# Small rows spread by TensorE, a reordered load queue, and transition matrices turned one pair later, in a four-layer graph network kernel

## The chip, the cores and the metric

The kernel runs on the eight cores of one Trainium2 chip. Each core works on its share of the graphs and nothing is exchanged. The metric is the device time of the slowest core, in microseconds (us).

## What is computed

The input is 128 graphs of 64 nodes with 512 features (`x`) and their weighted adjacency matrices (`adj`). Four layers follow; each adds its result to `x` and normalises the rows. Everything is fp32. The change touches the first:

```
Xw = X @ Wv + bv
e  = leaky_relu(sj + si + ab)      # sj = Xw @ aw[:512], si = Xw @ aw[512:]
alpha = A * exp(e)
transition = alpha / (sum(alpha) + 1e-12)
H = sum over k of (transition^k X) @ Wk[k] + bk[k]      # k = 0, 1, 2
x = layernorm(x + relu(H))
```

The second is a graph convolution of three steps (`W1` to `W3`, `b1` to `b3`), the third an attention with the adjacency as mask (`Wq`, `Wk`, `Wv`, with biases), the fourth a node gate from scores (`Wqk`, `Wv`).

## The kernel before

A core has 16 graphs, worked on as 8 pairs; a pair fills the 128 partitions. The layers run one behind the other, and within a layer the pairs overlap. The order of each engine's instructions is written out by hand; the engines meet through semaphores, and every queue is served in order.

**Products.** An fp32 matrix product is done in three passes: each operand is split into a high part, converted by ScalarE (L765), and a low part, the difference, computed by VectorE (`low`, L1004) or for some weights by POOL (L355). `rows_times` (L409 to L418) multiplies a pair's features by a 512x512 matrix in four chunks of three matmuls, `mix` (L420 to L424) multiplies by a 128x128 transition in three matmuls. A few fp32 matmuls without the split are left (L469, L474, L567).

**Layer 1.** `hop2`, `hop1` and `hop0` multiply x by `Wk[2]`, `Wk[1]` and `Wk[0]`. `hop2` is done in two halves, the second of which also has two columns of edge scores. `mix_hop1` adds transition times the hop-2 product to hop 1, `mix_hop0` adds transition times that to hop 0. Edge scores need the weights `Wv @ aw`, which VectorE computes once: eight multiply-and-sum instructions `edge_weight` (L1135 to L1139) from a row vector `aw` copied to all partitions (`aw_all`) and Wv as loaded (`raw2`); they then take `bv @ aw + ab` (L1157 to L1162). For each pair `edge_columns` (L1045) takes the scores from the bank, TensorE spreads one of them over the rows (`edge_broadcast`, L463), `transition` (L1054 to L1073) adds, takes the leaky relu, has ScalarE take the exponential, multiplies by the adjacency and scales into `blocks`, TensorE turns `blocks` (`turn_trans`, L471), and ScalarE and VectorE split the result (`trans_high`, `trans_low`). `hop_bias` and `hop_sum` (L1075 to L1084) close the pair.

**The order around the change.** TensorE's start is L498 to L510, its loop over pairs L511 to L529. In iteration p the loop mixes pair p, does the three hop products of pair p+2 and at its end turns the transition of pair p+2, which waits for VectorE's `transition(p+2)` of the same iteration:

```
mix_hop1(p)
hop2(p + 2)
mix_hop0(p)
hop1(p + 2)
edge_broadcast(p + 2)
hop0(p + 2)
turn_trans(p + 2)
```

VectorE's order is L1141 to L1200, ScalarE's L807 to L846.

**The loads.** All loads are issued by SyncE, in the order of L286 to L328: xT0, hop 2, hop 1, xT1, two broadcasts of halves of `aw`, Wv, hop 0, xT2, `bv`, `ab`, the adjacency, x0, five bias broadcasts (three of hop, `b3`, `bv2`), xT3, the turned adjacency, x1, then behind waits for split weights the GCN biases and weights and the rest of x. A matrix has four loads of 256 KB, one for each chunk. A broadcast reads one 2 KB row and writes it to all 128 partitions, 256 KB. xT has two buffers, so `load_xT(p)` (L278) waits for the low part of pair p−2.

**Biases.** VectorE adds the three hop biases into one (`add_bias`, L1090). Both calls (L1166, L1170) wait for all five bias broadcasts, which share one semaphore; the first stands ahead of `trans_low(0)`.

## Time and profile before

| | |
|---|---|
| runs of the kernel | 329.02, 327.86, 327.95 us; median 327.95 us |
| profiled execution, slowest core (core 2) | span 327.2 us |
| all cores in that execution | 315.2 to 327.2 us |
| TensorE matmuls | 302.4 us busy (92% of the span) |
| VectorE / ScalarE / POOL | 70% / 39% / 25% |
| HBM read | 20.45 MB, mean 70 GB/s moved |

The profiled execution has only its span, from the first to the last instruction of its slowest core; what lies around it shows in the 0.75 us between it and the median. The busy share of an engine is an average over stages: TensorE is at 50 to 90% in the first 41 us and above 95% nearly everywhere behind. The DMA engines are busy above 70% in the first 57 us and little afterwards.

### The profile page before, as it was taken

Reading aid. Unit: us, or ns where it says so; the run is one execution under the profiler, and the core shown is the slowest. Engines: PE = TensorE matmul, PEld = TensorE weight load, DVE = VectorE, ACT = ScalarE, POOL = GpSimd, SP = SyncE. Lnnn points to the kernel's source line nnn. Section 1 sums busy time; section 2 is a strip of 40 time slices with the busy share of each in tenths; the row PEclk is TensorE's granted clock in tenths of the full one; section 3 lists DMA queues with packets and bytes.
Section 4 is the critical chain, followed back from the end, with each engine's and each line's share of the span. In section 5 each row is a group of like instructions: output and inputs, shape, how many; then the busy total and the mean of one; then the engine's idle time right before and its main releaser. Section 6 shows DMA issues by size and latency. Waiting matters only on the chain.

```text
span 327.2 us, 4790 instructions; the slowest of 8 cores (315.2 to 327.2 us)
## 1 busy us (share of the span) xinstructions
PE 302.4 (92%) x1668; PEld 260.2 (80%) x1668; DVE 229.0 (70%) x641; ACT 126.4 (39%) x264; POOL 81.4 (25%) x89
## 2 busy tenths in 40 slices
PE   7859589999998999998999999999999999999990
PEld 6746487888787788886887888889898999999990
DVE  3667358586856856678879533477977888789885
ACT  4511112523342445543553223554433434445533
POOL 3012001012103300792446001642310404031111
PEclk9796959999999999999999999999999999999998
DMA  7987898013030030040330400000000000000113
GB/s 193 213 287 188 168 265 260 27 39 98 24 107 2 2 126 2 0 128 2 125 123 13 128 0 0 2 0 2 1 1 2 0 2 0 3 0 2 64 65 128
DMA packets 14135, 22.85 MB, mean 70 GB/s; under 512 B 2592, under 2 KB 3360, under 8 KB 14112
## 3 DMA queue, kind: packets, MB, share of 16 engines
q1 hardware_dynamic: 14112, 22.55, 24.2%
q8 instruction: 13, 0.21, 0.3%
q14 instruction: 10, 0.08, 0.1%
HBM read 20.45 MB, written 2.10 MB: 69 GB/s over the span
## 4 chain that ended last, share of the span: by engine, by line
PE 71%; DVE 11%; SPq 7%; DMA 5%; issue 3%; ACT 3%; DVEq 0%
PE bank L416 42%; PE bank L423 9%; PE bank L601 7%; DMA bias_v<-in_L_gnn_Wv_b_dram 5%; PE bank L406 5%; SPq L273 4%; PE bank L576 3%; DVE blocks L1012 3%; PE bank L624 2%; DVE bias_hop L1105 1%; ACT xs L779 1%; SPq L302 1%; ACT nodes L765 1%; DVE featT L1004 1%; DVE bank L1077 1%
## 5 line engine op out<-in xcount | busy, mean ns | idle before, releaser
L1004 DVE TENSOR_TENSOR nodes<-bank,nodes 128x512 fp32r<-128x512 f32 x48 | 33.2, 691 | 44.7 <-ACT nodes L765 44.5
L765 ACT ACTIVATE nodes<-bank 128x512 fp32r<-128x512 f32 x48 | 28.7, 598 | 85.2 <-PE bank L416 74.8
L416 PE MATMUL bank<-w_hop_edge_gcn,featT 128*128 128x256 f32 (+3 forms) x300 | 54.4, 336 | 2.2 <-DVE w_hop_edge_gcn L1004 2.2
L416 PE MATMUL bank<-w_hop_q_v_qk,featT 128*128 128x320 f32 (+1 forms) x288 | 55.8, 343 | 0.0
L416 PEld LDWEIGHTS bank<-w_hop_edge_gcn,featT 128*128 128x128 f32 x300 | 47.8, 207 | 8.4 <-ACT w_hop_edge_gcn L765 2.3
L416 PEld LDWEIGHTS bank<-w_hop_q_v_qk,featT 128*128 128x128 f32 x288 | 46.6, 189 | 4.4
L416 PE MATMUL bank<-w_gcn_v,featT 128*128 128x512 f32 x192 | 47.7, 397 | 0.0
L360 POOL TENSOR_TENSOR cols<-cols 128x1 f32<-128x1 f32 x32 | 18.1, 565 | 110.5 <-DVE cols L1024 110.5
L416 PEld LDWEIGHTS bank<-w_gcn_v,featT 128*128 128x128 f32 x192 | 35.6, 188 | 8.1
L779 ACT ACTIVATE xs<-xs,cols 128x512 f32<-128x512 f32 (+1 forms) x32 | 25.3, 804 | 19.2 <-DVE cols L1029 19.2
L416 PE MATMUL bank<-w_hop_k,featT 128*128 128x512 f32 x96 | 27.5, 435 | 4.3 <-ACT w_hop_k L765 4.2
L416 PEld LDWEIGHTS bank<-w_hop_k,featT 128*128 128x128 f32 x96 | 18.7, 205 | 9.4 <-ACT w_hop_k L765 4.4
L423 PE MATMUL bank<-nodes,blocksT 128*128 128x512 f32 x72 | 21.3, 414 | 4.9 <-DVE blocksT L1004 4.9
L416 PE MATMUL bank<-w_gcn_m,featT 128*128 128x512 f32 x96 | 24.1, 400 | 0.0
L601 PE MATMUL bank<-featT,w_gcn_m 128*128 128x256 f32 x192 | 23.9, 282 | 0.0
L601 PEld LDWEIGHTS bank<-featT,w_gcn_m 128*128 128x128 f32 x192 | 23.6, 188 | 0.5
L1017 DVE BATCH_NORM_STATS2 cols<-xs 128x6 f32<-128x512 f32 x32 | 22.2, 693 | 0.9
L423 PE MATMUL bank<-nodes,adjT 128*128 128x512 f32 x72 | 22.4, 420 | 0.0
L416 PEld LDWEIGHTS bank<-w_gcn_m,featT 128*128 128x128 f32 x96 | 18.0, 188 | 4.6 <-ACT featT L856 0.2
L423 PEld LDWEIGHTS bank<-nodes,blocksT 128*128 128x128 f32 x72 | 12.5, 193 | 6.9 <-issue 5.0
L355 POOL TENSOR_TENSOR w_gcn_m<-raw,w_gcn_m 128x512 fp32r<-128x512 f32 x4 | 5.2, 1289 | 50.2 <-ACT w_gcn_m L765 50.2
L1004 DVE TENSOR_TENSOR featT<-bank,featT 128x512 fp32r<-128x512 f32 x24 | 16.3, 682 | 1.3 <-ACT featT L765 1.3
(132 smaller groups left out, 463.8 us busy)
## 6 DMA issues: line engine op xcount, KB each, us to landing
raw<-in_L_gnn_Wk_dram SPq DMA_DIRECT2D x12, 256.0 KB, 7.0
raw<-in_L_gnn_W_dram SPq DMA_DIRECT2D x12, 256.0 KB, 9.2
xT_raw<-in_xT_dram SPq DMA_DIRECT2D x8, 256.0 KB, 4.7
xs<-in_x_dram SPq DMA_DIRECT2D x8, 256.0 KB, 4.9
out_dram<-xs SPq DMA_DIRECT2D x7, 256.0 KB, 2.0
raw<-in_L_gnn_Wv_dram SPq DMA_DIRECT2D x4, 256.0 KB, 12.4
raw<-in_L_gnn_Wq_w_dram SPq DMA_DIRECT2D x4, 256.0 KB, 3.6
raw<-in_L_gnn_Wk_w_dram SPq DMA_DIRECT2D x4, 256.0 KB, 3.9
```

The source lines that it names most:

```text
L273: sp.dma_start(raw[r][:, c, :], rows[:, c, :]).then_inc(s_raw[r][c], 16)
L360: nc.gpsimd.tensor_tensor(rstd[layer][p], var_eps[layer][p], minus_half, ALU.pow) \
L406: last = nc.tensor.transpose(dst[:, c * P:(c + 1) * P], src[:, c * P:(c + 1) * P], ident[:])
L416: last = mm(dst, featT[:, p % IN_FLIGHT, a, c, :], w[:, b, c, cols], start=c == 0 and i == 0, stop=stop and c == C - 1 and i == 2)
L423: last = mm(dst, mT[:, a, :], y[:, b, :], start=start and i == 0, stop=i == 2)
L576: last = mm(b, w_q2[:, a, o, c * P:(c + 1) * P], w_k2[:, h, o, :], start=o == 0 and i == 0, stop=o == C - 1 and i == 2)
L601: last = mm(dst, w_m2[:, a, d, j * P:(j + 1) * P], featT[:, two, b, d, :], start=d == 0 and i == 0, stop=d == C - 1 and i == 2)
L765: return nc.scalar.activation(dst, src, ACT.Copy)
L779: nc.scalar.activation(xs[:, p, part], xs[:, p, part], ACT.Identity, bias=shift[layer][p], scale=rstd[layer][p]).then_inc(s_norm[layer], 1)
L1004: ve.tensor_tensor(dst, src, high.bitcast(F32), ALU.subtract).then_inc(done, 1)
L1012: last = ve.tensor_scalar(dst[g, g], src[g, :], scale[g, :], None, ALU.mult)
L1017: ve.bn_stats(stats[l][p], xs[:, p, :]).then_inc(s_stats[l], 1)
```

## The change

- The row vectors of layer 1 (`aw`, `bv`, `ab`, the three rows of `bk`) are loaded as rows, on one or three partitions, in four small DMAs right behind hop 2, into tiles that are filled with other things later. `broadcast_rows` on TensorE spreads the two halves of `aw` and the sum of the three bias rows over all partitions by a matmul with ones as the stationary operand. VectorE reads `aw` from the banks; ScalarE copies the bias (`bias_hop_out`). The edge constant is computed on one partition and spread by a matmul of one column (`broadcast_const`).
- xT1 is loaded ahead of hop 1; the adjacency follows hop 0; x1 to x3, xT4 and xT5 and the GCN weights come earlier; `b3` and `bv2` later.
- In the start, ScalarE and VectorE put xT1 and y2 of pair 0 ahead of the split of hop 1, and the edge weights and the edge columns of pair 0 ahead of the low parts of hop 0. The edge scores stand inside `hop0(0)`, `edge_broadcast(1)` ahead of the loop.
- `turn_trans(p)` for p of 2 and above moves from the end of iteration p−2 to iteration p−1 behind `hop2(p+1)`, the last one into `support(0)`; its split moves with it.
- Three semaphores of `transition` become one.

The diff, without the semaphore names, with "..." for context left out:

```diff
@@ -70,8 +70,6 @@
     raw.append(sb("raw2", [P, C, D], stack=early))
-    aw_all = sb("aw_all", [P, 2, D], stack=early)
-    bv_all = sb("bv_all", [P, D], stack=early)
 slot4 = sb("w_gcn2_v2", [P, 2, C, D], F32R)
@@ -81,8 +79,8 @@
-bias_hops = [sb("bias_hop1", [P, D]), sb("bias_hop2", [P, D])]
-rw_partial = bias_hops[0]
+aw_rows = sb("aw_rows", [P, 2, D])
+rw_partial = aw_rows[:, 0, :]
 edge_raw = sb("edge_raw", [P, C, 2])
@@ -108,6 +106,8 @@
+hop_rows, bv_row, aw_row = bias_gcn3[0:GCN_STEPS, :], bias_v2[0:1, :], aw_rows[0:1]
+
 work = sb("work", [P, PAIRS, N])
@@ -126,7 +126,8 @@
-edge_const, minus_half, pad, ab_all, sums, const2 = col(), col(), col(), col(), col(3), col()
+edge_const, minus_half, pad, edge_one, sums, const2 = col(), col(), col(), col(), col(3), col()
+edge_one, sum_one = edge_one[0:1, :], sums[0:1, :]
 bq_col, bk_col, kb_col = col(C), col(C), col(C)
@@ -147,6 +148,8 @@
+aw_ps, bias_hop_ps, edge_const_ps = bank[6:8], bank[5], bank[4][:, 0:1]
+
 support_ps, feat_ps, setup_ps = [bank[1], bank[7]], [bank[6], bank[0], bank[2], bank[4]], [bank[3], bank[5]]
@@ -228,6 +232,7 @@
+AW_ROWS, BIAS_ROWS, CONST_ROW = 2, 3, 4
 ROW_WEIGHTS, CONST2 = range(2)
@@ -285,36 +290,40 @@
     load(HOP2)
+    for dst, rows in ((aw_row, aw0.rearrange("(a n) b -> b a n", a=2)), (bv_row, row(bv0)), (edge_one, row(ab0)),
+                      (hop_rows, bk0)):
+        sp.dma_start(dst, rows).then_inc(s["rows_loaded"], 16)
+    load_xT(1)
     load(HOP1)
-    load_xT(1)
-    for i in range(2):
-        sp.dma_start(aw_all[:, i, :], aw0[i * D:(i + 1) * D].rearrange("n b -> b n").broadcast_to([P, D])) \
-            .then_inc(s["edge_vec_loaded"], 16)
     load(EDGE)
     load(HOP0)
+    sp.dma_start(adj_nat[:], adj).then_inc(s["adj_loaded"], 16)
     load_xT(2)
-    sp.dma_start(bv_all[:], row(bv0).broadcast_to([P, D])).then_inc(s["edge_const_loaded"], 16)
-    sp.dma_start(ab_all, row(ab0).broadcast_to([P, 1])).then_inc(s["edge_const_loaded"], 16)
-    sp.dma_start(adj_nat[:], adj).then_inc(s["adj_loaded"], 16)
     load_x(0)
-    for dst, b in ((bias_hop[:], bk0[0]), (bias_hops[0][:], bk0[1]), (bias_hops[1][:], bk0[2]),
-                   (bias_gcn3[:], b3), (bias_v2[:], bv2)):
-        sp.dma_start(dst, row(b).broadcast_to([P, D])).then_inc(s["bias_loaded"], 16)
     load_xT(3)
+    load_x(1)
     sp.dma_start(adj_turned_raw[:], adj_turned).then_inc(s["adjT_loaded"], 16)
-    load_x(1)
+    wait_split(sp, HOP1)
+    load(GCN1)
+    load_x(2)
+    load_xT(4)
+    load(GCN2)
+    load_x(3)
+    load_xT(5)
+
     wait_split(sp, HOP0)
...
         sp.dma_start(dst[:], row(b).broadcast_to([P, D])).then_inc(s["gcn_bias_loaded"], 16)
-    wait_split(sp, HOP1)
-    load(GCN1)
-    load(GCN2)
+    sp.wait_ge(s["edge_weights"], 1)
+    sp.wait_ge(s["bias_hop"], 1)
+    for dst, b in ((bias_gcn3, b3), (bias_v2, bv2)):
+        sp.dma_start(dst[:], row(b).broadcast_to([P, D])).then_inc(s["bias_loaded"], 16)
     for dst, b in ((bq_col, bq2), (bk_col, bk2)):
...
     sp.dma_start(qk3_raw[:], Wqk3T.rearrange("(c p) n -> p c n", p=P)).then_inc(s["qk3_loaded"], 16)
-    for p in range(2, PAIRS):
+    for p in range(4, PAIRS):
         load_x(p)
@@ -369,7 +378,7 @@
-    pool.wait_ge(s["bias_loaded"], 16 * 5)
+    pool.wait_ge(s["bias_loaded"], 16 * 2)
@@ -451,8 +460,23 @@
+        if p < 2:
+            pe.wait_ge(*((s["edge_const"], 1), (s["bias_hop"], 1))[p])
         wait(pe, s_sum[0], p - 1)
         rows_times(hop0_ps[p % 2], p, w_hop0, stop=False, before_chunk=before_chunk)
+
+    def broadcast_rows():
+
+        pe.wait_ge(s["rows_loaded"], 16 * 4)
+        pe.wait_ge(s["small_ready"], 1)
+        for a in range(2):
+            mm(aw_ps[a], ones[0:1, :], aw_row[:, a, :], start=True, stop=True).then_inc(s["rows_mm"], 1)
+        mm(bias_hop_ps, ones[0:GCN_STEPS, :], hop_rows, start=True, stop=True).then_inc(s["rows_mm"], 1)
+
+    def broadcast_const():
+
+        pe.wait_ge(s["edge_one"], 1)
+        mm(edge_const_ps, ones[0:1, :], edge_one, start=True, stop=True).then_inc(s["rows_mm"], 1)
@@ -499,23 +523,28 @@
         nc.tensor.transpose(trans0T_ps, ident[:], ident[:])
+    def hop0_chunk(c):
+
+        if c == HALF:
+            edge_scores()
+        wait_split(pe, HOP0, c)
+
     hop2(0, before_chunk=lambda c: wait_split(pe, HOP2, c))
+    broadcast_rows()
+    hop2_part(1, 0)
+    broadcast_const()
     hop1(0, before_chunk=lambda c: wait_split(pe, HOP1, c))
     hop1(1)
-    hop2_part(1, 0)
-    hop0(0, before_chunk=lambda c: wait_split(pe, HOP0, c))
-    edge_scores()
-    pe.wait_ge(s["small_ready"], 1)
-    hop0(1, before_chunk=lambda c: edge_broadcast(0) if c == 1 else None)
-    hop2_part(1, 1, before_chunk=lambda c: turn_trans(0) if c == HALF else None).then_inc(s["hop2_mm"], 1)
+    hop0(0, before_chunk=hop0_chunk)
+    edge_broadcast(0)
+    hop2_part(1, 1).then_inc(s["hop2_mm"], 1)
+    hop0(1, before_chunk=lambda c: turn_trans(0) if c == C - 1 else None)
+    edge_broadcast(1)
     for p in range(PAIRS - 2):
         mix_hop1(p)
-        if p == 0:
-            hop2_part(2, 0)
-            edge_broadcast(1)
-            hop2_part(2, 1).then_inc(s["hop2_mm"], 1)
-        else:
-            hop2(p + 2)
+        hop2(p + 2)
+        if p > 0:
+            turn_trans(p + 1)
         if p + 3 == PAIRS:
@@ -526,10 +555,9 @@
         hop0(p + 2)
-        turn_trans(p + 2)
-
-
-    def support(k):
+
+
+    def support(k, before_chunk=None):
         pe.wait_ge(s["feat_hi"], k + 1)
@@ -538,8 +566,8 @@
             wait_split(pe, (GCN1, GCN2, GCN3)[slot_step(k)])
-        rows_times(support_ps[k % 2], slot_pair(k), (w_gcn1, w_gcn2, w_gcn3)[slot_step(k)]) \
-            .then_inc(s["support_mm"], 1)
+        rows_times(support_ps[k % 2], slot_pair(k), (w_gcn1, w_gcn2, w_gcn3)[slot_step(k)],
+                   before_chunk=before_chunk).then_inc(s["support_mm"], 1)
@@ -687,7 +715,7 @@
     mix_hop1(PAIRS - 2)
-    support(0)
+    support(0, before_chunk=lambda c: turn_trans(PAIRS - 1) if c == HALF else None)
     mix_hop0(PAIRS - 2)
@@ -804,25 +832,32 @@
+    def bias_hop_out():
+        act.wait_ge(s["rows_mm"], BIAS_ROWS)
+        copy(bias_hop[:], bias_hop_ps).then_inc(s["bias_hop"], 1)
+
     x0T_high(0)
...
         high_chunk(HOP2, c)
-    for c in range(C):
-        high_chunk(HOP1, c)
     x0T_high(1)
...
     for c in range(C):
+        high_chunk(HOP1, c)
+    bias_hop_out()
+    for c in range(C):
         high_chunk(HOP0, c)
+    edge_exp(0)
+    y2_high(1)
     x0T_high(2)
-    edge_exp(0)
     trans_high(0)
-    y2_high(1)
     act.wait_ge(s["edge_weights"], 1)
...
         y2_high(p + 2)
+        if p > 0:
+            trans_high(p + 1)
         if p + 3 < PAIRS:
@@ -843,7 +878,6 @@
             high_chunk(m, c)
-        trans_high(p + 2)
@@ -907,6 +941,7 @@
     y1_high(PAIRS - 2)
+    trans_high(PAIRS - 1)
     node_high(0)
@@ -1063,16 +1098,17 @@
         ve.tensor_tensor_reduce(out=e, in0=e, in1=adj_nat[:, p, :], scale=1.0, scalar=0.0,
-                                op0=ALU.mult, op1=ALU.add, accum_out=rowsum0[p]).then_inc(s["alpha0"], 1)
-        dve.wait_ge(s["alpha0"], p + 1)
-        ve.tensor_scalar(rowsum0[p], rowsum0[p], ROWSUM_EPS, None, ALU.add).then_inc(s["den0"], 1)
-        dve.wait_ge(s["den0"], p + 1)
-        ve.reciprocal(inv0[p], rowsum0[p]).then_inc(s["inv0"], 1)
-        dve.wait_ge(s["inv0"], p + 1)
+                                op0=ALU.mult, op1=ALU.add, accum_out=rowsum0[p]).then_inc(s["row0"], 1)
+        dve.wait_ge(s["row0"], 3 * p + 1)
+        ve.tensor_scalar(rowsum0[p], rowsum0[p], ROWSUM_EPS, None, ALU.add).then_inc(s["row0"], 1)
+        dve.wait_ge(s["row0"], 3 * p + 2)
+        ve.reciprocal(inv0[p], rowsum0[p]).then_inc(s["row0"], 1)
+        dve.wait_ge(s["row0"], 3 * p + 3)
         wait(dve, s["trans0T_mm"], p - 1)
...
     def hop_bias(p):
+        dve.wait_ge(s["bias_hop"], 1)
         dve.wait_ge(s["hop_mm"], p + 1)
@@ -1086,11 +1122,6 @@
             q // IN_FLIGHT * GROUP_SLOTS + q % IN_FLIGHT + 1, s["feat_lo"])
-
-    def add_bias(b):
-
-        dve.wait_ge(s["bias_loaded"], 16 * 5)
-        link(ve.tensor_tensor(bias_hop[:], bias_hop[:], b[:], ALU.add))
@@ -1135,39 +1166,43 @@
         for a in range(2):
-            link(ve.tensor_tensor_reduce(out=junk, in0=raw[2][:, c, :], in1=aw_all[:, a, :], scale=1.0, scalar=0.0,
+            link(ve.tensor_tensor_reduce(out=junk, in0=raw[2][:, c, :], in1=aw_ps[a], scale=1.0, scalar=0.0,
                                          op0=ALU.mult, op1=ALU.add, accum_out=edge_raw[:, c, a:a + 1]))
+
+    def edge_constant():
+
+        dve.wait_ge(s["rows_loaded"], 16 * 4)
+        for a in range(2):
+            link(ve.tensor_tensor_reduce(out=junk[0:1, :], in0=bv_row, in1=aw_row[:, a, :], scale=1.0, scalar=0.0,
+                                         op0=ALU.mult, op1=ALU.add, accum_out=sum_one[:, 1 + a:2 + a]))
+        link(ve.tensor_tensor(sum_one[:, 1:2], sum_one[:, 1:2], sum_one[:, 2:3], ALU.add))
+        ve.tensor_tensor(edge_one, edge_one, sum_one[:, 1:2], ALU.add).then_inc(s["edge_one"], 1)
...
         low_chunk(HOP2, c)
+    x0T_low(1)
+    y2_low(0)
+    edge_constant()
     for c in range(C):
         low_chunk(HOP1, c)
-    x0T_low(1)
-    y2_low(0)
-    dve.wait_ge(s["edge_vec_loaded"], 16 * 2)
+    dve.wait_ge(s["rows_mm"], CONST_ROW)
+    ve.tensor_copy(edge_const, edge_const_ps).then_inc(s["edge_const"], 1)
+    dve.wait_ge(s["rows_mm"], AW_ROWS)
     for c in range(C):
...
         .then_inc(s["edge_weights"], 1)
+    dve.wait_ge(s["edge_const"], 1)
+    edge_columns(0)
     for c in range(HALF, C):
         low_chunk(HOP0, c)
-
-    dve.wait_ge(s["edge_const_loaded"], 16 * 2)
-    for a in range(2):
-        link(ve.tensor_tensor_reduce(out=junk, in0=bv_all[:], in1=aw_all[:, a, :], scale=1.0, scalar=0.0,
-                                     op0=ALU.mult, op1=ALU.add, accum_out=sums[:, 1 + a:2 + a]))
-    link(ve.tensor_tensor(edge_const, sums[:, 1:2], sums[:, 2:3], ALU.add))
-    link(ve.tensor_tensor(edge_const, edge_const, ab_all, ALU.add))
-    edge_columns(0)
-    x0T_low(2)
     transition(0)
-    add_bias(bias_hops[0])
-    trans_low(0)
     y2_low(1)
     edge_columns(1)
-    add_bias(bias_hops[1])
+    trans_low(0)
+    x0T_low(2)
     for p in range(PAIRS - 2):
@@ -1176,6 +1211,8 @@
         edge_columns(p + 2)
+        if p > 0:
+            trans_low(p + 1)
         hop_bias(p)
@@ -1191,7 +1228,6 @@
             x1T_low(1)
-        trans_low(p + 2)
         if p == 1:
@@ -1324,6 +1360,7 @@
     y1_low(PAIRS - 2)
+    trans_low(PAIRS - 1)
     node_low(0)
```

## Rows read from the trace of the kernel before

**Rows 1.** The view of the cores: span and mean granted clock.
```profile
core 2: 327.2 us, clock 0.970
...
core 3: 319.8 us, clock 0.980
```

**Rows 2.** TensorE's timeline, core 2: start, us, operation, count, idle before.
```profile
10.29 3.37 PE L416 MATMUL bank<-w_hop_edge_gcn,featT 128*128 128x256 f32 x15 [0.33 <-DVE w_hop_edge_gcn L1004]
...
25.05 6.08 PE L416 MATMUL bank<-w_hop_k,featT 128*128 128x512 f32 x12 [4.20 <-ACT w_hop_k L765]
...
30.96 1.40 PE L416 MATMUL bank<-w_hop_edge_gcn,featT 128*128 128x2 f32 x12
...
41.89 1.62 PE L423 MATMUL bank<-nodes,blocksT 128*128 128x512 f32 x3 [4.86 <-DVE blocksT L1004]
...
112.09 0.93 PE L423 MATMUL bank<-nodes,blocksT 128*128 128x512 f32 x3
```

**Rows 3.** TensorE's timeline, core 3.
```profile
38.78 0.93 PE L423 MATMUL bank<-nodes,blocksT 128*128 128x512 f32 x3 [1.81 <-DVE blocksT L1004]
...
50.25 0.93 PE L423 MATMUL bank<-nodes,blocksT 128*128 128x512 f32 x3
...
106.19 0.93 PE L423 MATMUL bank<-nodes,blocksT 128*128 128x512 f32 x3
```

**Rows 4.** Who waited for whom, TensorE, core 2: us in total, times, longest.
```profile
PE bank L423 <- DVE blocksT L1004: 4.9, 1, 4.9
...
PE bank L416 <- ACT w_hop_k L765: 4.2, 1, 4.2
...
PE bank L474 <- DVE blocks L1012: 3.0, 5, 1.3
```

**Rows 5.** The chain of waits, core 2: start, us, what.
```profile
23.37 17.22 DMA bias_v<-in_L_gnn_Wv_b_dram
...
49.38 2.80 PE bank L416 x12
...
57.07 2.88 PE bank L416 x24
...
67.11 0.81 PE bank L423 x3
```

**Rows 6.** Stretches of core 2: length, busy us (count) of each engine, clock, DMA.
```profile
25.00:28.00 3.00, 2.87 (x6) 1.66 (x6) 2.90 (x7) 1.22 (x2) 1.60 (x1) 0.50 0.36 124
...
67.00:77.90 10.90, 10.57 (x59) 8.82 (x58) 8.60 (x24) 3.48 (x7) 1.85 (x2) 1.00 0.20 60
...
88.80:100.60 11.80, 10.49 (x58) 8.76 (x58) 8.19 (x22) 4.00 (x8) 3.07 (x3) 1.00 0.28 89
```

**Rows 7.** DMA issues of the page: KB each, us to landing.
```profile
cols<-in_L_gnn_ab_dram SPq DMA_DIRECT2D x1, 0.5 KB, 12.0
```

**Rows 8.** TensorE's timeline, core 2, fp32 matmul of the third layer.
```profile
174.76 1.02 PE L567 MATMUL bank<-bias_hop,ones 128*128 128x512 f32 x2
```

**Rows 9.** VectorE's timeline, core 2.
```profile
23.09 0.69 DVE L1138 CUSTOM_DVE_ANT_0 rw_row<-raw,aw_all 128x512 f32<-128x512 f32 x1
...
23.82 1.63 DVE L1138 CUSTOM_DVE_ANT_0 rw_row<-raw,aw_all 128x512 f32<-128x512 f32 x1
...
62.17 0.69 DVE L1083 SCALAR_TENSOR_TENSOR xs<-bank,xs 128x512 f32<-128x512 f32 x1
...
142.00 0.68 DVE L1215 SCALAR_TENSOR_TENSOR featT<-bank,featT 128x512 fp32r<-128x512 f32 x1
...
143.20 4.89 DVE L1105 TENSOR_SCALAR bias_hop<-raw,cols 128x512 f32<-128x512 f32 x1
```

**Rows 10.** POOL's timeline, core 2.
```profile
141.49 1.31 POOL L377 TENSOR_TENSOR xs<-xs,bias_gcn 128x512 f32<-128x512 f32 x1
...
142.75 5.05 POOL L355 TENSOR_TENSOR w_hop_q_v_qk<-raw,w_hop_q_v_qk 128x512 fp32r<-128x512 f32 x4
```

**Rows 11.** TensorE's timeline, core 7.
```profile
11.07 3.35 PE L416 MATMUL bank<-w_hop_edge_gcn,featT 128*128 128x256 f32 x15 [1.82 <-DVE w_hop_edge_gcn L1004]
```

More of the change, by code:

```diff
@@ L183, in build @@
         names = """
-            edge_vec_loaded edge_const_loaded bias_loaded col_loaded qk3_loaded adj_loaded out_stored
+            rows_loaded bias_loaded col_loaded qk3_loaded adj_loaded out_stored
             pool_const w_hi w_lo_dve w_lo_pool dve_setup small_ready edge_weights
+            rows_mm bias_hop edge_one edge_const
             set_mm set_hi set_out row_weights bq_loaded qk3_hi qk3_lo key_bias
             x0T_hi x0T_lo hop2_mm y2_hi y2_lo s_mm diag0 edge_i edge_bc_mm edge_sum edge_lrelu edge_exp
-            alpha0 den0 inv0 trans0 trans0T_mm trans0T_hi trans0T_lo hop1_mm y1_hi y1_lo hop_mm hop_bias
+            row0 trans0 trans0T_mm trans0T_hi trans0T_lo hop1_mm y1_hi y1_lo hop_mm hop_bias
             gcn_bias_loaded adjT_loaded adjT_hi adjT_lo
```

## The prediction

> **What bounds the kernel now.** The view of the cores comes first: the profiled execution ends with core 2 at 327.2 us, while core 3, with the same program, ends at 319.8 [rows 1]. The time is that of the slowest core, so I ask where core 2 lost what core 3 did not. TensorE's timelines give three stretches, by two marks: the first use of a transition matrix (`mix_hop1(0)`, the first L423) and `mix_hop1(6)`. Core 2 [rows 2]: 41.89 before the first mark, 70.2 between them (112.09 − 41.89), 215.1 behind. Core 3 [rows 3]: 38.78, 67.4, 213.6. So the change must be read in the first two stretches; the third, two thirds of the span, is all but untouched and dense on TensorE.
>
> In stretch one, the waits of TensorE name 4.9 us for `blocksT` and 4.2 us for the hop-0 matrix [rows 4]. The chain of waits says what ended the first: the DMA of `bias_v`, issued at 23.37 and 17.22 us on its way [rows 5]. It held VectorE's `add_bias` (L1093), which waits for all five biases, and in VectorE's order the turned transition stands behind that add. It is a wait for a bias of the third layer. Both waits cost twice: after the 4.2 us idle the granted clock is 0.50 (1.2 instead of 2.4 GHz, [rows 6]) and the twelve matmuls of `hop0(0)` take 6.08 us [rows 2], against 2.80 for twelve of 512 columns at full clock [rows 5]; after the 4.9 us the first mix takes 1.62 for three matmuls, where core 3, out of a wait of 1.81, takes 0.93 [rows 2, 3].
>
> In stretch two the wait of `turn_trans` (L474) for `blocks` is 3.0 us over five times [rows 4]: at the end of each pair TensorE runs dry until VectorE has the pair's transition, though the mix that needs it comes a pair later. A pair takes 10.9 us, the fifth 11.8 [rows 6].
>
> **The change, part by part.**
> *Loads.* Removed ahead of the first transition: two `aw`, one `bv` and three hop-bias broadcasts of 256 KB each, and `ab`; `b3` and `bv2` move behind. Added: four small DMAs behind hop 2, four more issues on SyncE's queue. `ab` (0.5 KB), the one small load there is among these, landed 12.0 us after its issue [rows 7], behind everything queued ahead, so the queue is far ahead of the engines and four issues cost nothing. Hop 1 lands one 256 KB load later (xT1 is ahead), about 1 us, but will not be wanted before 14.2. Wv and hop 0 move up by two loads, some 2 us. SyncE now blocks on xT4 and xT5 until `x0T_low(2)` and `(3)`; behind stand GCN2, the GCN biases and `b3`, all wanted after 70 us: nothing.
>
> *New work in front*, on core 2. TensorE ends `hop2(0)` at 13.66 (10.29 + 3.37, [rows 2]), as before. Then three fp32 matmuls of 512 columns. L567, one of 512 and one of a single column, took 1.02 with the drain [rows 8]; so 0.85 to 1.0 each; 0.85 makes 2.6 us at full clock, 5.1 at half. I take 3.3, as that 3.37 for 15 short matmuls shows the clock half risen: 17.0. `hop2_part(1, 0)` 1.4 (half of the 2.88 of a whole hop 2, [rows 5]): 18.4. The chain that decides is VectorE's. y2 copy on ScalarE to 14.2; `y2_low` to 14.9; `edge_constant`, two products and two small sums, 1.9, to 16.8; four hop-1 lows of 0.65 to 19.4; a copy; eight products of 0.73, start to start (23.09 to 23.82, [rows 9]), 5.9, to 25.5; the split: edge weights at 25.8. TensorE has hop 1 of both pairs and two chunks of hop 0 till then (18.4 + 5.6 + 1.4 = 25.4), nearly dense. Then edge scores 1.4 [rows 2], edge columns 0.4, two hop-0 lows 1.3 that now stand behind them on VectorE (TensorE idle some 1.2), the last chunk 0.7, the broadcast 0.3, `hop2_part(1, 1)` 1.4, `hop0(1)` 2.8, a broadcast and `trans_low`: first mark at 34.7.
>
> *The port.* Some of the eight products took 1.63 instead of 0.69 while POOL split hop 0 [rows 9]. The new ones read `aw` from PSUM. The nearest rows: at 142.00, inside a POOL add of 141.49 to 142.80, a VectorE operation with one operand in a bank and one in SBUF took 0.68; at 143.20 one with SBUF operands alone, beside POOL, took 4.89 [rows 9, 10]. I take 0.69 for the products; the other end is two at 1.63, +1.9 us. The Trainium skill, "SBUF — State Buffer", section "SBUF: two separate sides", says that a VectorE instruction with two SBUF inputs and a GpSimd one that reads SBUF block each other; each new product has only one SBUF input, so by that rule too the 1.9 is saved.
>
> *Other cores and the clock.* Core 7 ends `hop2(0)` at 14.42 (11.07 + 3.35, [rows 11]), 0.8 behind core 2: 35.5. The stall of 1.2 us with thin edge-score matmuls ahead may cost a phase at half clock; core 2 lost 3.3 us so after 4.2 idle, core 3's 1.81 left it at full clock. I take 1.0 for the slowest of eight: first mark 36.5, bounds 34.7 and 40.5 (3.3 and 1.9 on top of 35.5, less 0.2 of overlap). For core 2 that is −5.4.
>
> *First pair.* Its 14.3 us (41.89 to 56.2, which is 67.11 less one pair) were 11.5 on core 3 (38.78 to 50.25, [rows 3]), which ran it at full clock. With no long idle ahead: −2.8.
>
> *The turn one pair later.* The matrix turned after `hop2(p+2)` is now one finished most of a pair earlier. At least the 3.0 us of waits go [rows 4]. At most the drain and the dependent starts around each turn go too. Dense, from the chain's pieces [rows 5]: 0.81 + 2.88 + 0.81 + 2.80 + 0.1 + 2.80 + 0.1 = 10.3 against 10.9 (three pairs), 11.8 (fifth), 11.5 (first, with 0.1 more in it) and 11.5 (sixth, of which two turns of x1, 0.8, stay): 1.8 + 1.5 + 1.1 + 0.4 = 4.8. What is late next? VectorE, which has `trans_low` (0.28) ahead of the hop bias now. `hop_sum` ended at 62.86 [rows 9], 2.9 behind the y2 matmuls (57.07 + 2.88); with 0.28 it is 3.2, while TensorE has 0.1 + 0.7 + 2.8 = 3.6 to do before `hop0(p+2)` asks for it. Covered, but just. Range 3.0 to 4.8; taken 4.8.
>
> *Stretch three.* On core 2 the 4.89 us beside POOL's four splits of 5.05 us [rows 9, 10] delayed TensorE by the 1.5 us between 215.1 and 213.6; core 3 escaped. A fraction of a microsecond decides which comes first. Taken −0.4, bounds −1.5 and 0.
>
> *Sum.* 327.2 − 5.4 − 2.8 − 4.8 − 0.4 = 313.8 us of span. The median of the runs shown, 327.95, lies 0.75 above the profiled span; I add that: **314.6 us** (rounded up). Own range: first mark 34.7 and 1.1 more in stretch three, 311.7; upward 4.0, 1.8 and 0.4 are the bounds, not all at once, 318.5.
>
> **Rivals.**
> *The front is given back* (0.13): half clock and port together bring the first mark to 40.5; 314.6 + 4.0 = 318.6. For: core 2 was twice at half clock in the front. Against: the DMA behind the long stall is gone.
> *The pair stays at 10.9* (0.08): another VectorE or ScalarE wait ends it and the turn brings nothing: 314.6 + 4.8 = 319.4. For: the slack of 0.4. Against: VectorE is busy 8.6 of 10.9 us [rows 6].
> *Slower* (0.03): `broadcast_rows` stands in TensorE's order ahead of all of hop 1 and waits for four small DMAs queued behind hop 2. If they take the 12.0 us of `ab` [rows 7], issued by 5.5, that is 17.5 instead of 13.7, and with half clock behind it some +6, 320.6; it decides from 29 us on, where 15.3 us more give 330. Against: hop 2, just ahead of them, was in use by 10.29. The Trainium skill, "DMA: Bandwidth & Descriptors", section "🎯 Rules for kernel authors", warns that transfers under 64 KB pay mostly overhead, and these are 4 bytes to 6 KB; by it the first step of this rival is possible, the second is not.
> *It does nothing* (0.03): the loads of x and of GCN weights, now earlier, take the room in the queue, and the first mark stays where it is; 327.
>
> **Chances.** Forecast 0.73. "Same" means within 0.5%, about what a measurement of this kernel can tell from no change. Faster: 0.73 + 0.13 + 0.08 = 0.94; same 0.03; slower 0.03. The range holds the forecast's own and the first two rivals: 310.5 to 319.5.
>
> **What would show it.** Right: L1093 and its wait gone; edge weights near 26; first mark at 34 to 37 on all cores, core 2 no outlier; pairs 10.3 apart with no wait at `turn_trans`; 213.6 or 215.1 behind the second mark; the products 0.69 throughout. Wrong: a wait at the row broadcasts; products of 1.63; granted clock 0.5 after 25 us; pairs near 10.9 with the wait moved to `hop0` or `mix_hop0`.

## The result and the profile after

Before 328.38 us (median of 4 runs on this chip), after **317.71 us** (317.53 to 318.58, 4 runs); ratio 0.9696, 95% interval 0.9667 to 0.9724, which is 10.0 us less (the medians differ by 10.7). Some executions fall into a slower state, in which one die has a lower granted clock, and medians, ratios and profiles here leave them out. Forecast were 314.6, range 310.5 to 319.5: the direction and the range held, the time came out 3.1 us above the forecast. The view of the cores, after:

```profile
core 0: 312.5 us, clock 0.977
core 1: 315.7 us, clock 0.967
core 2: 313.4 us, clock 0.978
core 3: 313.8 us, clock 0.979
core 4: 312.9 us, clock 0.978
core 5: 312.4 us, clock 0.978
core 6: 313.9 us, clock 0.985
core 7: 312.4 us, clock 0.978
```

The cores lay 12.0 us apart, now 3.3. The two marks of the prediction say where that comes from. In what follows "first mark" is the start of the first mix, "between" the time to `mix_hop1(6)`, "behind" the rest. After, first marks are at 36.3 to 39.8, **62.3 us lie between on every core**, and 213.6 to 213.9 behind. Before it was 33.9 to 41.9, 67.4 to 70.2, and 213.6 (215.1 on two cores). So the middle stretch gained 5 to 8 us on every core. In the front the latest core of before, core 2 at 41.9, is at 37.2, but the earliest, core 6 at 33.9, is at 38.0; the mean of the eight fell only from 38.1 to 37.3.

TensorE's timeline on core 1, the slowest, up to the first mark and then the first mix of the next five pairs:

```profile
10.15 3.54 PE L425 MATMUL bank<-w_hop_edge_gcn,featT 128*128 128x256 f32 x15 [0.29 <-DVE w_hop_edge_gcn L1039]
13.63 3.78 PE L473 MATMUL bank<-aw_rows,ones 1*128 1x512 f32 x4
17.20 1.91 PE L474 MATMUL bank<-bias_gcn,ones 3*128 3x512 f32 x2
19.04 2.93 PE L425 MATMUL bank<-w_hop_edge_gcn,featT 128*128 128x256 f32 x12
21.90 0.38 PE L479 MATMUL bank<-cols,ones 1*128 1x1 f32 x2
22.21 5.86 PE L425 MATMUL bank<-w_hop_q_v_qk,featT 128*128 128x512 f32 x24
27.91 1.56 PE L425 MATMUL bank<-w_hop_k,featT 128*128 128x512 f32 x6
29.31 1.39 PE L425 MATMUL bank<-w_hop_edge_gcn,featT 128*128 128x2 f32 x12
31.84 2.69 PE L425 MATMUL bank<-w_hop_k,featT 128*128 128x512 f32 x6 [1.14 <-issue]
...
39.79 0.93 PE L432 MATMUL bank<-nodes,blocksT 128*128 128x512 f32 x3
...
50.06 0.85 PE L432 MATMUL bank<-nodes,blocksT 128*128 128x512 f32 x3
...
60.24 0.85 PE L432 MATMUL bank<-nodes,blocksT 128*128 128x512 f32 x3
...
70.65 0.85 PE L432 MATMUL bank<-nodes,blocksT 128*128 128x512 f32 x3
...
80.84 0.85 PE L432 MATMUL bank<-nodes,blocksT 128*128 128x512 f32 x3
...
91.03 0.85 PE L432 MATMUL bank<-nodes,blocksT 128*128 128x512 f32 x3
```

Pairs now start 10.2 to 10.4 us apart and no wait stands in them; the 4.9, 4.2 and 3.0 us of [rows 4] are gone. What is left are TensorE's short waits, all of the front (columns: total, times, longest):

```profile
PE bank L425 <- DVE w_hop_edge_gcn L1039: 2.5, 4, 0.8
PE bank L525 <- POOL ident L353: 1.5, 1, 1.5
PE bank L425 <- issue: 1.1, 1, 1.1
```

The wait for `ident` is at the kernel's start; the "issue" is that at 31.84, TensorE waiting for the low parts of hop 0 behind the edge columns.

The front shows a loss that no list of waits names. The row matmuls (L473, L474) take 13.63 to 19.04, 5.4 us, and the half hop 2 behind them 2.9, without any idle time. The windows of core 1 (the stretch, its length, busy time of TensorE, weight load, VectorE, ScalarE, POOL; then granted clock, DMA share, GB/s) show it as clock:

```profile
11.00:14.00 3.00, 3.00 (x14) 2.78 (x14) 0.00 (x0) 0.27 (x1) 0.00 (x0) 0.50 1.04 234
14.00:17.00 3.00, 3.00 (x4) 1.12 (x4) 2.53 (x8) 2.40 (x5) 0.00 (x0) 0.50 0.99 352
17.00:20.00 3.00, 3.00 (x7) 1.29 (x6) 2.14 (x4) 0.85 (x2) 0.00 (x0) 0.50 1.04 324
20.00:23.00 3.00, 3.00 (x15) 2.64 (x14) 0.69 (x2) 1.82 (x4) 2.52 (x2) 0.69 1.07 356
```

TensorE is busy throughout, at 0.50 up to 20 us. VectorE pays for it: it copies the edge constant ahead of the products, and that comes out of the one-column matmul L479, which in TensorE's order stands behind all of this. VectorE's timeline, core 1:

```profile
22.31 0.16 DVE L1190 COPY cols<-bank 128x1 f32<-128x1 f32 x1 [3.17 <-PE bank L479]
22.44 0.69 DVE L1169 CUSTOM_DVE_ANT_0 rw_row<-raw,bank 128x512 f32<-128x512 f32 x1
...
28.49 0.17 DVE L1195 TENSOR_TENSOR w_hop_edge_gcn<-edge_raw,w_hop_edge_gcn 128x8 fp32r<-128x8 f32 x1
```

On the other seven cores L479 starts at 18.0 to 19.2 and the last product ends by 25.8.

### The profile page after: what moved, and what is told of

The parts are those of the page before. It is cut to its first block, busy times and chain, and to the rows that moved or that the text cites. A ratio compares the mean times of both kernels' runs of the same rounds, so it can differ in the third digit from the quotient of the medians.

```text
span 315.7 us, 4811 instructions; the slowest of 8 cores (312.4 to 315.7 us)
## 1 busy us (share of the span) xinstructions
PE 303.0 (96%) x1676; PEld 260.8 (83%) x1676; DVE 222.1 (70%) x640; ACT 125.6 (40%) x265; POOL 81.2 (26%) x89
## 4 chain that ended last, share of the span: by engine, by line
PE 93%; DMA 2%; DVE 2%; issue 1%; ACT 1%; SPq 1%
PE bank L425 60%; PE bank L432 11%; PE bank L629 7%; PE bank L415 6%; PE bank L604 3%; DMA raw<-in_L_gnn_Wk_dram 2%; PE bank L652 2%; PE bank L473 1%; PE bank L653 1%; PE bank L474 1%; PE bank L493 0%; DVE xs L1358 0%; ACT xs L807 0%; DVE cols L1052 0%; SPq L278 0%
## 5 line engine op out<-in xcount | busy, mean ns | idle before, releaser
L793 ACT ACTIVATE nodes<-bank 128x512 fp32r<-128x512 f32 x48 | 28.7, 598 | 91.5 <-PE bank L425 77.4
L425 PEld LDWEIGHTS bank<-w_hop_edge_gcn,featT 128*128 128x128 f32 x300 | 47.0, 205 | 9.7 <-issue 3.8
L425 PE MATMUL bank<-w_hop_k,featT 128*128 128x512 f32 x96 | 25.6, 415 | 1.1 <-issue 1.1
L425 PEld LDWEIGHTS bank<-w_hop_k,featT 128*128 128x128 f32 x96 | 17.9, 194 | 5.0 <-issue 1.2
L432 PE MATMUL bank<-nodes,blocksT 128*128 128x512 f32 x72 | 20.4, 401 | 0.0
L364 POOL TENSOR_TENSOR w_hop_q_v_qk<-raw,w_hop_q_v_qk 128x512 fp32r<-128x512 f32 x8 | 10.3, 1318 | 27.2 <-ACT w_hop_q_v_qk L793 27.2
```

The lines of the kernel that those rows point to most:

```text
L364: nc.gpsimd.tensor_tensor(w[:, L, c, 0:D], raw[r][:, c, :], w[:, H, c, 0:D].bitcast(F32), ALU.subtract) \
L425: last = mm(dst, featT[:, p % IN_FLIGHT, a, c, :], w[:, b, c, cols], start=c == 0 and i == 0, stop=stop and c == C - 1 and i == 2)
L432: last = mm(dst, mT[:, a, :], y[:, b, :], start=start and i == 0, stop=i == 2)
L793: return nc.scalar.activation(dst, src, ACT.Copy)
```

## The experiments

All runs in one table; the ratio is to the kernel before on the same chip, and the marks are those of the profiled execution, lowest and highest of the eight cores. The chips differ (before took 327.1 to 329.3 us on them), so runs are compared by ratio. The edits are cut to their core: "..." stands for lines left out, and the ends of some lines are left out too.

| run | us | ratio (95%) | first mark | between |
| --- | --- | --- | --- | --- |
| after | 317.71 | 0.9696 (0.9667–0.9724) | 36.3–39.8 | 62.3 |
| e1_turn | 323.8 | 0.9856 (0.9781–0.9931) | 33.7–43.6 | 62.5–66.0 |
| e2_bias | 325.26 | 0.9946 (0.9902–0.9989) | 31.6–40.5 | 68.0–72.1 |
| e3_both | 321.15 | 0.9802 (0.9762–0.9842) | 31.9–41.3 | 63.0–69.9 |
| e5_both_xt | 318.95 | 0.9728 (0.9669–0.9787) | 32.2–40.9 | 63.1 |
| e8_dma_back | 318.5 | 0.9725 (0.9664–0.9785) | 36.6–41.0 | 62.3 |
| e4_weights_first | 316.36 | 0.9654 (0.9615–0.9693) | 33.7–38.6 | 62.3 |
| e10_rows_alone | 315.13 | 0.9599 (0.9545–0.9653) | 34.0–36.7 | 62.3 |
| e7_filled | 313.92 | 0.9593 (0.9532–0.9654) | 32.6–36.2 | 62.3 |
| e6_rows_full | 313.32 | 0.9568 (0.9525–0.9612) | 33.8–35.5 | 62.3 |
| e9_full_and_filled | 313.26 | 0.9526 (0.9483–0.9568) | 32.5–34.7 | 62.3 |
| e11_weights_in_sbuf | 316.38 | 0.9632 (0.9569–0.9694) | 34.7–39.5 | 62.3 |

**The turn alone.** The kernel before with only the turn moved, on TensorE, ScalarE and VectorE alike:

```
                 else:
                     hop2(p + 2)
+                    turn_trans(p + 1)
...
                 hop0(p + 2)
-                turn_trans(p + 2)
```

> The kernel before with only the turn of the transition matrices one pair later. My theory: the turn is worth the same on every core, 67.4 to 62.3 us between the first mark and mix_hop1(6), so about 5 us off the time (323.3 us), with the first mark of the slowest core still near 40 to 42. Rival (VectorE bounds a pair, and the turn helped only together with the rest): the stretch stays at 66 us or more and the time above 327.

Measured 1.4% less, about 4.7 us (the interval gives 2.3 to 7.2), near the 5 of the theory; "between" fell to 62.5 to 66.0, and what is above 62.5 is in the first pair, 10.5 to 13.0 us (on core 0 in the third too). The first mark still differs by 10 us from core to core.

**The biases alone.** The kernel before with the three hop biases on a semaphore of their own:

```
-                dve.wait_ge(s["bias_loaded"], 16 * 5)
+                dve.wait_ge(s["hop_biases_loaded"], 16 * 3)
```

> The kernel before with the three hop biases on a semaphore of their own, so that the adds no longer wait for b3 and bv2; same loads in the same order. My theory: the wait for bias_v was most of the slowest core's lateness, so its first mark falls from 41.9 to 36 to 39, the first pair runs at full clock, and the time falls by 4 to 6 us (323.5 us). Rival (the load queue is full and something else in it is as late, hop 0 above all): the first mark of the slowest core stays at 40 or more and the time falls by less than 2 us.

Measured 0.5% less, 1.8 us: real, but small, and the rival's number, not the 4 to 6 of the theory. The slowest first mark is 40.5, by hop 0 and the half clock behind the wait for it. On other cores the mark is earlier, but the gain is lost again: core 5 has its first mark at 35.9 and 72.1 us "between", where ScalarE waits 4.63 us for xT of a later pair. Both together:

> The kernel before with both: the later turn and the biases' own semaphore; no rows spread by TensorE, no other order of loads. My theory: the two carry the whole gain, time 317 to 319 us, equal to the changed kernel's 317.7 within 1.5. Rival (spread rows and reordered loads carry some 3 us of their own): 320 us or more.

Measured 2.0% less, 6.5 us, the sum of the two and short of the 317 to 319 of the theory: something of the change is missing. "Between" is 63 on some cores and 68 to 70 on those with the earliest first marks. ScalarE's timeline, core 7 of this kernel:

```profile
54.73 0.63 ACT L766 ACTIVATE featT<-xT_raw 128x512 fp32r<-128x512 f32 x1 [6.50 <-DMA xT_raw<-in_xT_dram]
```

SyncE's issue of that load, the same core:

```profile
47.85 0.44 SPq L280 DMA_DIRECT2D xT_raw<-in_xT_dram  x1
```

The x of pair 4 is issued at 47.85, behind all the GCN loads, and ScalarE waits 6.50 us for it. An early core lost there what it had won, and the slowest core of this kernel, core 0, is such a one: first mark 36.6, 68.9 between. So the same kernel with two pairs of x ahead of each GCN matrix, close to where the change has them (there the first GCN matrix goes first):

```
+            load_x(2)
+            load_xT(4)
             load(GCN1)
+            load_x(3)
+            load_xT(5)
             load(GCN2)
...
-            for p in range(2, PAIRS):
+            for p in range(4, PAIRS):
```

> The kernel of e3 (later turn, biases on their own semaphore) with the loads of x2, xT4, x3 and xT5 ahead of the GCN weights they stood behind. My theory: in e3 the cores that were early at the first mark lost it again in the next stretch (63.0 to 69.9 us instead of 62.3) because xT4 was issued at 47.9 us behind 14 other loads; with it earlier the stretch is 62.3 to 63.5 on all cores, the slowest core is the one with the latest hop 0 (first mark 41), and the time falls from 321 to 319. Rival (it is the bytes in the queue and not the issue's place): the stretch still spreads up to 67 or more and the time stays at 321.

"Between" is 63.1 on all cores, and the ratio 0.9728. The marks show what the load order does; in the time the step from e3 (0.9802) is not clear of noise. With the turn, the biases and the order of x alone the kernel is some 1 us from the whole change, and the intervals overlap: that the spread rows and the rest of the new order of loads gain anything as the change has them is not shown. What stays is a late core, as before (core 0, TensorE):

```profile
24.20 0.92 PE L421 MATMUL bank<-w_hop_k,featT 128*128 128x512 f32 x3 [2.59 <-POOL w_hop_k L360]
25.88 1.62 PE L421 MATMUL bank<-w_hop_k,featT 128*128 128x512 f32 x3 [0.76 <-POOL w_hop_k L360]
28.14 2.90 PE L421 MATMUL bank<-w_hop_k,featT 128*128 128x512 f32 x6 [0.64 <-issue]
```

TensorE still waits for hop 0, and behind the waits runs at half clock (1.62 for three matmuls, 0.92 before).

**The loads.** The change with the two `aw` broadcasts and that of `bv` put back in their places in the queue, into tiles that nothing reads:

```
             load(HOP1)
+            for i in range(2):
+                sp.dma_start(aw_all[:, i, :], aw0[i * D:(i + 1) * D].rearrange("n b -> b n").broadcast_to([P, D])) \
+                    .then_inc(s["unused_loaded"], 16)
             load(EDGE)
             load(HOP0)
+            sp.dma_start(bv_all[:], row(bv0).broadcast_to([P, D])).then_inc(s["unused_loaded"], 16)
```

> The changed kernel with the two aw broadcasts and the bv broadcast of 256 KB put back into the queue at their old places, into tiles nobody reads. My theory: in the changed kernel the loads are ahead of the engines (hop 0 is split at 19.6 us and wanted at 27.9), so three more cost little: first mark within 1 us, time 317.7 to 319. Rival (the freed queue is what made the first mark even): hop 0 or Wv is late on some cores, first marks spread to 40 or more, and the time rises to 320 or above.

The first marks are 1.3 us later in the mean (38.6 against 37.3), the time 0.3% longer with overlapping intervals. In place of one core at 0.50 from 11 to 20 us three are, and these are the three at 40.8 to 41.0. Such cores have a mean clock of 0.967 or 0.968. In the three other executions of the change one, four and two cores have that clock, and they are its longest, so it happens without the loads too; the profiled execution of the change is among its luckier ones. That the three loads cost anything is not shown.

**The order on VectorE.** The copy of the edge constant behind the products, and hop 0's low parts ahead of the edge columns:

```
-            dve.wait_ge(s["rows_mm"], CONST_ROW)
-            ve.tensor_copy(edge_const, edge_const_ps).then_inc(s["edge_const"], 1)
             dve.wait_ge(s["rows_mm"], AW_ROWS)
             for c in range(C):
...
+            dve.wait_ge(s["rows_mm"], CONST_ROW)
+            ve.tensor_copy(edge_const, edge_const_ps).then_inc(s["edge_const"], 1)
+            for c in range(HALF, C):
+                low_chunk(HOP0, c)
             dve.wait_ge(s["edge_const"], 1)
             edge_columns(0)
-            for c in range(HALF, C):
-                low_chunk(HOP0, c)
```

> The changed kernel with VectorE's edge weights ahead of the copy of the edge constant, and its two hop-0 lows ahead of the edge columns. My theory: VectorE waited 3.2 us for TensorE's one-column matmul only because of the order, and TensorE 1.1 us for the hop-0 lows; then the edge weights are ready near 25.5 instead of 28.7 us, the wait is gone and the first mark comes 1.1 to 3 us earlier on every core: time 315.5 us. Rival (TensorE's own work ahead of hop 0, at half clock, is the bound, and the edge weights were ready in time): the first mark moves by less than 0.5 us and the time stays at 317.5.

From the end of the products to the first mark the cores take 10.8 to 12.2 us in the change; in this kernel five of them take 9.7. The mean first mark falls from 37.3 to 35.3. The slowest core, 7, is at 38.6 all the same, without idle time: at 0.50 from 9 to 23 us, its row matmuls take 5.4 us as above. Its edge weights are ready at 25.5, not at 28.7, but TensorE comes to them only at 30.95. So the time, 316.36 where 315.5 was expected, is not clear of the change's (0.9654 and 0.9696, overlapping intervals).

**The row matmuls on all partitions.** On top of the last edit, the tiles are zeroed by POOL (the loads of the rows wait for that) and all 128 rows go through the array, so that only the contraction's height differs:

```
-                    mm(aw_ps[a], ones[0:1, :], aw_row[:, a, :], start=True, stop=True)
+                    mm(aw_ps[a], ones[:], aw_rows[:, a, :], start=True, stop=True)
...
-                mm(bias_hop_ps, ones[0:GCN_STEPS, :], hop_rows, start=True, stop=True)
+                mm(bias_hop_ps, ones[:], bias_gcn3[:], start=True, stop=True)
```

> The kernel of e4 with the three row matmuls done with all 128 partitions (the rows' tiles are zeroed first) instead of one or three; same columns, same count. My theory: the granted clock fell to 0.5 right behind the row matmuls on a core that had entered them at 1.0, because matmuls on one partition do not hold the clock; with 128 it stays, hop 2 of pair 1 takes 1.6 instead of 2.2 to 2.9 us, and first marks fall by about 1 us: 315.5 us. Rival (the clock falls from the idle time between the chunks of hop 2, whatever the row matmuls are): no change, 316.4.

and the same edit on the change alone:

> The changed kernel with its row matmuls on all 128 partitions and nothing else. Theory (the half clock behind thin matmuls is the main loss of the front, the order on VectorE the smaller one): the slowest first mark falls from 39.8 to 36 to 37, and the time from 317.7 to 314.5 to 315.5. Rival (the order on VectorE, whose wait for the one-column matmul of the edge constant held the edge weights, is the larger): the marks stay near 37 to 38 and the time is 316 or more.

Measured 313.32 (0.9568 where e4 has 0.9654) and 315.13 (0.9599 where the change has 0.9696); the intervals are apart in both pairs. The theory of e10 held: slowest first mark 36.7, time within its band. e6 gained more than its theory had. TensorE on core 1 of e10, to be laid beside core 1 of the change:

```profile
13.48 2.77 PE L476 MATMUL bank<-aw_rows,ones 128*128 128x512 f32 x4
16.08 1.02 PE L477 MATMUL bank<-bias_gcn,ones 128*128 128x512 f32 x2
16.54 1.99 PE L428 MATMUL bank<-w_hop_edge_gcn,featT 128*128 128x256 f32 x12
18.45 0.38 PE L482 MATMUL bank<-cols,ones 1*128 1x1 f32 x2
```

and its windows:

```profile
11.00:14.00 3.00, 3.00 (x14) 2.81 (x14) 0.00 (x0) 0.29 (x1) 0.00 (x0) 0.50 1.00 280
14.00:17.00 3.00, 3.00 (x7) 1.20 (x6) 2.56 (x8) 2.38 (x5) 0.00 (x0) 0.79 1.03 344
17.00:20.00 3.00, 3.00 (x20) 2.66 (x19) 2.97 (x8) 2.79 (x5) 1.66 (x1) 1.00 1.02 311
```

Both cores start the rows within 0.15 us of each other, both with 0.50 behind them. With one and three rows the clock stays at 0.50 and L479 comes at 21.90; with 128 it rises and the same matmul comes at 18.45, 3.45 earlier. The first mark is 3.47 earlier (36.32 against 39.79). On all eight cores the window from 17 to 20 us has 0.50 to 0.68 in the change and 1.00 in e10, and 1.00 too in before, which has no row matmuls: in the change cores that had the full clock lose it behind the thin matmuls. Core 6 of the change:

```profile
14.00:17.00 3.00, 3.00 (x7) 1.17 (x6) 2.10 (x6) 2.67 (x5) 0.00 (x0) 1.00 1.01 327
17.00:20.00 3.00, 3.00 (x16) 2.76 (x16) 2.74 (x8) 2.62 (x5) 1.69 (x1) 0.64 1.01 374
```

e10 also tells what the order on VectorE is worth once the rows are full. Its TensorE still has the 1.14 us idle on every core; on four cores the clock stays full behind it and the first mark comes 9.5 us after the products, on the other four it falls to 0.50 to 0.66 in the window from 29 to 32 us and they take 11.0 to 11.5. In e6 all eight take 9.7.

**The gaps ahead of them.** On top of e4, three transposes that nothing reads ahead of chunks 1 to 3 of the first hop 2, where TensorE waits for split weights:

```
+                if c > 0:
+                    for _ in range(3):
+                        nc.tensor.transpose(trans0T_ps, ident[:], ident[:])
```

> The kernel of e4 with three transposes nobody reads put ahead of each of the last three chunks of hop 2, where TensorE waits for loads. My theory as rival to e6's: it is the idle time between the chunks that costs the clock; filled, no core is at 0.5 from 9 to 25 us, the slowest first mark falls from 38.6 to 35 or 36, and the time to 314. Rival (of e6): the fall comes behind the row matmuls all the same, and the transposes cost up to 1 us: 316.4 to 317.5.

and with the row edit as well, the best version:

> Theory: what is left in the front is TensorE at half clock, lost in two places, at the row matmuls (mended by 128 partitions) and in the gaps between the chunks of the first hop 2 (mended by unread transposes). With both on top of the edit that puts the edge weights first, the granted clock from 11 to 25 us is 0.9 or more on all cores, the first marks lie within 1.5 us of each other at 33 to 34.5, 62.3 us stand behind them, and the time is 311 to 312.5 us. Rival: the gaps and the row matmuls cost the same microseconds once; then it is 313 to 314, as with either edit alone.

e7 has 313.92, near the 314 of its theory; the slowest first mark is 36.2, and cores 1 and 2 are still at 0.50 from 11 to 14 us. It also has the counter-example to the thin matmuls: cores 0 and 6 run them at full clock and keep it. On core 0 they start at 11.92 us, and its windows are:

```profile
14.00:17.00 3.00, 3.00 (x18) 2.11 (x17) 2.93 (x8) 1.29 (x3) 0.00 (x0) 1.00 0.93 300
17.00:20.00 3.00, 3.00 (x15) 2.42 (x14) 2.90 (x8) 2.32 (x4) 1.78 (x2) 1.00 0.99 343
```

The other six of e7 have 0.50 to 0.88 there. Core 1 of e9:

```profile
11.00:14.00 3.00, 3.00 (x16) 2.04 (x16) 1.02 (x2) 1.65 (x4) 0.00 (x0) 1.00 0.95 294
14.00:17.00 3.00, 3.00 (x19) 2.33 (x18) 2.90 (x9) 1.52 (x3) 0.00 (x0) 1.00 0.97 316
```

Seven cores hold 1.00 from 11 to 26 us (core 3 has 0.72 up to 14), and seven first marks lie between 32.5 and 33.7. The time, 313.26, is above the 311 to 312.5 expected and in the 313 to 314 of the rival, but on a chip where before took 329.31; by the ratio it is 15.6 us less than before, where the change has 10.0. Against e6 and e7 alone (0.9568, 0.9593) the intervals overlap. The clock and the marks speak for the two edits adding up; the time doesn't decide it.

**The port.** On top of e4, ScalarE copies the spread `aw` rows into SBUF, so that the products read two SBUF operands, as before the change:

```
-    in0=raw[2][:, c, :], in1=aw_ps[a], scale=1.0, scalar=0.0,
+    in0=raw[2][:, c, :], in1=aw_sb[a], scale=1.0, scalar=0.0,
```

> The kernel with the edge weights first, but with the two spread weight rows copied by ScalarE into SBUF, so that the products of the edge weights read SBUF alone. Theory (a VectorE operation that reads two SBUF operands is held up by POOL's splits, one that reads a bank is not): of the eight products those that run beside POOL's split of hop 0 (2.5 us) take 1.2 to 1.7 us instead of 0.69, the edge weights come 1 to 2.5 us later, and the time is 317 to 319 us. Rival (the 1.63 of before had another cause, such as a load landing): all products at 0.69, and the time within 0.5 us of 316.4.

VectorE on core 1:

```profile
18.66 0.67 DVE L1177 CUSTOM_DVE_ANT_0 rw_row<-raw,bq_row 128x512 f32<-128x512 f32 x1
...
19.38 1.65 DVE L1177 CUSTOM_DVE_ANT_0 rw_row<-raw,qk_raw 128x512 f32<-128x512 f32 x1
...
21.07 1.67 DVE L1177 CUSTOM_DVE_ANT_0 rw_row<-raw,bq_row 128x512 f32<-128x512 f32 x1
...
22.78 0.69 DVE L1177 CUSTOM_DVE_ANT_0 rw_row<-raw,qk_raw 128x512 f32<-128x512 f32 x1
```

POOL, the same core:

```profile
18.27 3.92 POOL L365 TENSOR_TENSOR w_hop_k<-raw,w_hop_k 128x512 fp32r<-128x512 f32 x2 [14.72 <-ACT w_hop_k L794]
```

On each of the eight cores exactly two of the eight products, both beside POOL's splits, take 1.63 to 1.67 (the product at 18.66, inside the first split too, does not); the eight sum to 7.4 us against 5.5. In the change and in e4 all 64 take 0.67 or 0.69, beside the same splits. The theory held for the products. For the whole kernel it did not: 316.38 is what e4 has, not the 317 to 319 expected, and by the ratio (0.9632, 0.9654) the two are not told apart.

## Why the prediction was off by 3 us

**The middle stretch was read rightly.** The turn and the first pair were put at 7.6 together (70.2 to 62.6); core 2 had 70.2, and every core now has 62.3. A dense pair was put at 10.3 and is 10.2 to 10.4. `hop_bias` with `trans_low` ahead of it did stay covered. By themselves the bias wait was worth 1.8 us (e2) and the turn 4.7 (e1); the prediction had 4.8 for the turn.

**The step that failed is the front**, by size. Put at 36.5 on the slowest core, bounds 34.7 and 40.5, it is 39.79: +3.3. In the sum for core 2 as it stood (34.7), core 1 differs by 5.1:
- The row matmuls were taken at 3.3 us "as that 3.37 for 15 short matmuls shows the clock half risen". They took 5.4, and `hop2_part(1, 0)` 2.9 instead of 1.4. I took the clock to go on rising because TensorE is busy; here it did not, and with the same matmuls on 128 rows (e10) it did. +3.5 at L479.
- "The chain that decides is VectorE's" held on seven cores (products done at 24.5 to 25.8; edge weights forecast for 25.8). On core 1 TensorE got into that chain through the edge constant: weights at 28.66, +2.9.
- Behind the weights 11.1 us instead of 8.9. "The last chunk 0.7" is a miscount: `edge_scores` stands ahead of two chunks of `hop0(0)`, +0.7. The six matmuls took 2.49 start to start, where 1.40 is full clock, and the half hop 2 behind them 0.5 more: behind the idle 1.14 the clock is 0.52 from 32 to 35 us. The allowance of 1.0 for that covered all eight cores and was too small. This term missed on every core: the other seven had their weights at 25.0 to 26.2, as forecast, and took 10.4 to 11.8 us from there.

**Three smaller terms.** Behind the second mark 213.6 was measured where 214.7 was taken: −1.1. No core of the change had the 4.89 us collision, but one or two cores had the 215 again in five of the eleven experiments, e9 among them; it comes and goes with the execution. That no core of the change had it is luck, and it hides 1.1 us of the front's miss. What lies around the span is 1.8 us (317.53 for 315.7), not 0.75: of the executions of before, only the 329.02 fits the span of 327.2 with that, and I had set the span against a median of others. +1.0. The middle stretch gave −0.3. Together 3.3 − 0.3 − 1.1 + 1.0 = 2.9, the difference between 314.6 and the 317.5 of the profiled execution; the median is 0.2 above that.

**The loads.** "SyncE now blocks on xT4 and xT5 …: nothing" missed what the new order brings: without it, early cores lose up to 7 us between the marks (e3), with it none (e5). The sum had no term for it, because core 2 of before does not pay it: its third pair is 10.9 like the others. With the middle stretch shorter it does count: the slowest core of e3 is one that pays. That "between" came out at 62.3 needed this part of the change too, and the sum had that right without seeing it.

**The port** was right: 0.69 throughout, and the end I did not take, two products at 1.63 and +1.9, is what e11 measures with SBUF operands. This is the rule of the Trainium skill that the prediction cited ("SBUF — State Buffer", "SBUF: two separate sides"): e11, with two SBUF inputs, has 1.63 to 1.67 beside POOL, e4, with one, 0.69.

**Rivals.** "The front is given back" (0.13) came nearer than the forecast: 318.6 with a first mark of 40.5, where 317.7 and 39.8 were measured, and half clock was its cause; the port part of it did not happen. Its sign, a clock of 0.5 after 25 us, is there too, 0.52 to 0.68 in one window on six of the eight cores. "The pair stays at 10.9", the late rows and "it does nothing" fell: no wait for the rows is in the trace.

## What to carry to other kernels

Sort the cores by a few marks before reading waits: a stretch that is the same on all cores is priced from its instructions, one that is not from its disturbances. When a large broadcast is replaced by a matmul with few rows, price it at half clock together with what follows it, or fill the contraction to 128 partitions with zeros, which here gave about 3 us (0.9696 to 0.9599, 0.9654 to 0.9568). Without that, the kernel that keeps the broadcasts and has the turn, the bias semaphore and the order of x (e5) is as fast as the whole change within the noise: test the parts before crediting the largest. Don't let a one-column result stand ahead of a long chain on another engine when it is needed only behind it.

## What the runs showed of the hardware

- TensorE can be busy without a gap and still be granted 0.50: core 1 above from 11 to 20 us, and core 7 of e4 up to 23. The Trainium skill, "TensorE: Matmul & The Clock Gate", section "🎯 Why this matters for your kernels", ties drops in the middle of a kernel to idle gaps between matmuls. In the late core of e5 the drop does stand behind idle time (2.59 and 0.76 us). It doesn't in core 6 of the change: 1.00 from 11 to 17 us, then 0.64 from 17 to 20 with no idle time, where e10 has 1.00. The measurement decides.
- The height of the contraction counts, but not alone. In the five kernels with matmuls of 1 and 3 rows (the change, e4, e7, e8, e11) 38 of 40 cores have 0.50 to 0.88 from 17 to 20 us; in the three with 128 rows (e6, e9, e10) all 24 have 0.98 or 1.00, with the same columns and no more time (at full clock the pair for `aw` takes 1.72 us start to start on core 1 of e9, 1.82 on core 0 of e7). The two that kept 1.00 with thin rows are of e7, with the gaps filled. What in them made the difference is open.
- The granted clock of the first microseconds differs from core to core in the same program (0.50 to 1.00 from 11 to 14 us in the change), and one core at 0.50 sets the time of all eight. With the gaps in the first hop 2 filled (2.5 us in four on core 1 of the change) four of the eight cores of e7 and seven of e9 have 1.00 from 8 to 14 us, and 6 of the 88 cores of the other eleven kernels.
- A product with two SBUF operands beside POOL's split takes 1.65 instead of 0.69, and POOL's two splits are held up as well. Where they run beside the products alone, from 19.7 us on, they take 2.96 to 2.98 us in e11 (cores 0, 5, 7) and 2.52 to 2.56 in e4 (cores 2, 3, 7); where they start earlier, beside VectorE's low parts of hop 1, they are longer in both (up to 4.13 and 3.57).
